# A fourth piece in the stacked operands of the attention scores, 128 rows in place of 96

## The chip, the cores and the metric

The kernel runs on one core of one Trainium2 chip. The metric is the device time of the whole kernel in microseconds (us), the median of several runs.

## What is computed

The input x is 128 graphs of 128 nodes with 256 features in float32, and adj is one 128 x 128 adjacency matrix with ones on its diagonal. Four residual layers follow on one another, each on h = relu(layernorm(x)): a bilinear attention without softmax, masked and normalised by its norm; an attention with 8 heads of 32 features; a graph attention with a leaky relu and an elu; a maximum over neighbours. The second is the one around the change:

```python
q = (x @ Wq + bq).reshape(b, n, H, HD)
k = (x @ Wk + bk).reshape(b, n, H, HD)
v = (x @ Wv + bv).reshape(b, n, H, HD)
scores = jnp.einsum('bqhd,bkhd->bhqk', q, k) / jnp.sqrt(jnp.float32(HD))
scores = scores + (1.0 - adj)[None, None, :, :] * -1000000000.0
attn = jax.nn.softmax(scores, axis=-1)
out = jnp.einsum('bhqk,bkhd->bqhd', attn, v).reshape(b, n, d)
return out @ Wo + bo
```

## The kernel before, in words

**Groups and the pipeline.** The 128 graphs are taken in 32 groups of 4. The program is fully unrolled into 37 iterations; in iteration i the engines work on six groups at once, g0 to g5 (group i down to group i - 5), each at another stage of the four layers. Every engine has a function `iteration` in which the order of its steps is written out by hand (PE L614, ScalarE L813, VectorE L1151, POOL L1333, the DMA queue SP L402). Engines wait for each other by semaphores only.

**Precision by parts.** Large products are made of float16 parts: a value is its high part plus its low part, and `product` (L462) makes three matmuls, high with high, high with low, low with high. They accumulate in PSUM.

**The score operands.** A head has only 32 features, so for the scores the parts are stacked along the rows instead, and one matmul does all the products. Q^T and K^T of a group come out of PE as two halves m = 0, 1 of 128 features (4 heads) by 512 columns (4 graphs x 128 nodes). ScalarE writes the high part and VectorE the low part into `q` and `k` (L207, one tile each, [P, C, 2, COLS]; L736, L728, L991, L984). The heads must be moved to other partitions, and this is done by way of DRAM, all on the one DMA queue of SP: `spill` (L363) writes both parts of a half, 256 KB, to `q_spill` or `k_spill` in DRAM, and `stack` (L371) waits until this has landed and reads it back piece by piece, one DMA of 128 KB for each entry of Q_PARTS or K_PARTS (L73, L74), each into 32 rows of `q_stack` or `k_stack` (L209). A `spill` also waits until the stack of the group before has been read.

**The scores.** `scores(g, u)` (L537, matmul L544) is one of eight units of a group, u = 4 m + b: four matmuls (4 heads) of STACK rows, 128 stationary and 128 moving columns, into the PSUM bank S. With b = 0 PE first waits for all pieces of the half, of k and of q (L541, L542). VectorE takes the maxima from S (L1008), ScalarE the exponentials (L752), POOL normalises (L1313), PE turns the probabilities (L553) and weighs the values (L566).

**The order on SP.** An iteration of SP is this, strictly in order, so a wait holds all that is behind it:

```python
stack_queries(g2, 0)
spill_keys(g2, 1)
store(g5, 0)
stack_keys(g2, 1)
spill_queries(g2, 1)
load(i.ahead(1), 0)
stack_queries(g2, 1)
spill_keys(g1, 0)
spill_queries(g1, 0)
stack_keys(g1, 0)
```

`store` (L359) waits for POOL's last operation on a finished group (L1321). The half m = 0 is used by PE in `scores(g2, 0)`, near the end of an iteration; the half m = 1 in `scores(g3, 4)` of the next iteration, where PE's order is

```python
project_out(g4, 0)
layer2(g5, 7)
turn_probs(g3, 0)

scores(g3, 4)
layer2(g5, 8)
```

`layer2(g5, 7)` is L598, `layer2(g5, 8)` is L603; the latter reads att2T, which ScalarE copies out of PSUM (L690).

Of the kernel before, what the change touches and what calls it, by code (L numbers as in the profile page):

```python
# [69 lines left out]

Q_PARTS = (0, 0, 1)  # L73
K_PARTS = (0, 1, 0)  # L74
STACK = len(Q_PARTS) * HD


# [35 lines left out]
def counts(value):  # L113

    return value > 0
# [21 lines left out]
def build(nc, x, adj, w0q, w0k, w0v, w1q, b1q, w1k, b1k, w1v, b1v, w1o, b1o, w2, a2, beta2, b3, out):  # L137
    ctx = ExitStack()
    with ctx:
# [210 lines left out]
        def _(sp):  # L350
# [12 lines left out]
            def spill(g, m, parts, spills, spilled, stacked, drained):  # L363

                sp.wait_ge(R1[m].drained.sem, R1[m].drained.at(g, drained))

                if counts(g.ahead(-1).times(16 * len(Q_PARTS))):
                    sp.wait_ge(stacked[m], g.ahead(-1).times(16 * len(Q_PARTS)))
                sp.dma_start(spills[g.parity][m], parts[:, m]).then_inc(spilled[m], 16)

            def stack(g, m, spills, pieces, stacks, spilled, stacked):  # L371


                sp.wait_ge(spilled[m], g.times(16, 16))
                for r, part in enumerate(pieces):
                    sp.dma_start(stacks[g.parity][r * HD:(r + 1) * HD, m * HQ:(m + 1) * HQ, :],
                                 spills[g.parity][m].rearrange("(h d) i n -> i d h n", h=HQ)[part])\
                        .then_inc(stacked[m], 16)
# [9 lines left out]
            @for_group  # L388
            def stack_keys(g, m):
                stack(g, m, k_spill, K_PARTS, k_stack, k_spilled, k_stacked)  # L390

            @for_group
            def stack_queries(g, m):
                stack(g, m, q_spill, Q_PARTS, q_stack, q_spilled, q_stacked)

# [25 lines left out]
        def _(pe):  # L421
# [115 lines left out]
            def scores(g, u):  # L537
                m, b = divmod(u, GB)
                fill(S, g, u)
                if b == 0:  # L540
                    pe.wait_ge(k_stacked[m], g.times(16 * len(K_PARTS), 16 * len(K_PARTS)))  # L541
                    pe.wait_ge(q_stacked[m], g.times(16 * len(Q_PARTS), 16 * len(Q_PARTS)))  # L542
                for h in range(HQ):
# [841 lines left out]
```

## Time and profile before

| | |
|---|---|
| median of 3 runs | 1399.07 us |
| lowest and highest run | 1394.84, 1400.23 us |
| the profiled execution's own time | 1401.42 us |
| its span, first to last instruction | 1399.6 us |
| mean granted clock of TensorE | 0.963 of 2.4 GHz |
| instructions | 34715 |
| moved by the DMA queue of SP | 120.04 MB in 111280 packets |

A profile shows one execution. Its views used here are: the page with the busy time of each engine; windows, the same for a stretch of time; groups of instructions by line and form, with the mean duration in ns and the idle time of the engine just before them, put down to what ended it ("issue" is time in which nothing that the profile shows was waited for); the waits, who waited for whom; the timeline; and the chain of waits, which goes back from the last instruction to whatever released each step. PE is TensorE's matmuls, PEld its weight loads, DVE is VectorE, ACT is ScalarE, POOL is GpSimd, SPq is the queue of SyncE that issues the DMAs. A form such as 96x128 is partitions by elements.

### The profile page before, as it was taken

The numbers are of one execution on the slowest core, as the hardware profiler recorded it, in microseconds if no ns is written. First come the engines' busy times: TensorE is split into PE (matmuls) and PEld (weight loads), VectorE is DVE, ScalarE is ACT, GpSimd is POOL, SyncE is SP. The second block draws the span as 40 slices with busy tenths as digits, with TensorE's granted clock in tenths as the row PEclk, the third lists the DMA queues.
The fourth block names the chain that finished last, engine by engine and source line by source line (L and its number), as shares of the span: only waits on it lengthen the run. The fifth ranks groups of instructions, "written<-read, shape, count | busy, mean of one in ns | idle before, by whom it ended". The sixth has DMA issues, their size and how long they took to land.

```text
span 1399.6 us, 34715 instructions
## 1 busy us (share of the span) xinstructions
PE 1293.3 (92%) x11029; PEld 924.0 (66%) x11029; DVE 1177.3 (84%) x4880; ACT 1070.1 (76%) x3545; POOL 900.4 (64%) x1355
## 2 busy tenths in 40 slices
PE   3689999999999999999999999999999999998653
PEld 2356777777777777777777777777777777765421
DVE  3457899999999999999999999999999999987542
ACT  3147888888888888888888888888888888887622
POOL 1236687666776777767667677776767777864521
PEclk9699999999999999999999999999999999999965
DMA  3033233223332333322332233322333233322000
GB/s 103 16 91 99 85 106 106 77 76 107 107 100 76 107 99 107 98 77 85 107 106 91 85 103 103 106 87 78 95 106 107 81 94 99 92 92 80 27 16 15
DMA packets 111460, 122.24 MB, mean 87 GB/s; under 512 B 10544, under 2 KB 94768, under 8 KB 111280
## 3 DMA queue, kind: packets, MB, share of 16 engines
q1 hardware_dynamic: 111280, 120.04, 28.3%
q8 instruction: 89, 1.46, 0.5%
q14 instruction: 91, 0.75, 0.2%
HBM read 69.67 MB, written 50.33 MB: 86 GB/s over the span
## 4 chain that ended last, share of the span: by engine, by line
PE 83%; issue 4%; DVE 4%; POOL 3%; ACT 3%; DMA 1%; SPq 1%; POOLq 0%; DVEq 0%; ACTq 0%
PE R L466 38%; PE PT L553 8%; PE PV L566 6%; PE R L459 6%; PE O L466 5%; PE S L544 5%; PE R L603 4%; PE R L610 4%; PE R L508 4%; PE R L503 2%; ACT hp L690 1%; PE R L586 1%; PE R L598 1%; POOL probs L1313 1%; POOL xhat L1243 1%
## 5 line engine op out<-in xcount | busy, mean ns | idle before, releaser
L752 ACT ACTIVATE probs<-scores,negmax 128x128 f32<-128x128 f32 x1024 | 395.6, 393 | 6.6 <-DVE negmax L1008 6.6
L1313 POOL TENSOR_TENSOR probs<-probs,rsums 128x512 f32<-128x512 f32 x256 | 277.4, 1089 | 111.4 <-DVE rsums L1018 110.8
L1008 DVE CUSTOM_DVE_ANT_0 scores<-S,mask 128x128 f32<-128x128 f32 x1024 | 234.8, 286 | 10.8 <-PE S L544 6.6
L1243 POOL TENSOR_SCALAR xhat<-x,negmean,rstd 128x256 f32<-128x256 f32 x384 | 232.0, 616 | 10.7
L752 ACT ACTIVATION_READ_ACCUMULATOR probs<-scores,negmax 128x1 f32 x1024 | 197.5, 193 | 0.0
L916 DVE BATCH_NORM_STATS2 stats<-x 128x6 f32<-128x256 f32 x512 | 185.8, 415 | 9.4 <-DMA x<-in_x 5.0
L553 PE MATMUL PT<-ident,probs 128*128 128x128 f32 x1024 | 159.2, 278 | 4.0 <-ACT probsT L690 4.0
L696 ACT ACTIVATE hT_high<-R 128x512 f16<-128x512 f32 x192 | 110.6, 591 | 59.6 <-PE R L459 58.4
L910 DVE SCALAR_TENSOR_TENSOR hT_low<-R,hT_high 128x512 f16<-128x512 f32 x192 | 128.7, 684 | 30.1 <-ACT hT_high L696 26.1
L1303 POOL TENSOR_TENSOR relsq<-relT 128x512 f32<-128x512 f32 x32 | 33.3, 1040 | 184.7 <-DVE relT L949 184.7
L459 PE MATMUL R<-ident,xhat 128*128 128x128 f32 x768 | 122.4, 284 | 20.1 <-DVE hT_low L910 8.2
L553 PEld LDWEIGHTS PT<-ident,probs 128*128 128x128 f32 x1024 | 116.7, 142 | 30.0 <-issue 13.1
L1235 POOL TENSOR_TENSOR rstd<-veps,minus_half 128x4 f32<-128x4 f32 x128 | 129.3, 1010 | 0.0
L690 ACT ACTIVATE probsT<-PT 128x512 f32<-128x512 f32 x192 | 112.8, 588 | 5.6 <-PE PT L553 1.1
L459 PEld LDWEIGHTS R<-ident,xhat 128*128 128x128 f32 x768 | 87.5, 144 | 31.7 <-issue 19.0
L566 PE MATMUL PV<-probsT,v 128*32 128x128 f32 x2048 | 103.4, 285 | 0.5 <-DVE probsT L905 0.4
L544 PE MATMUL S<-k_stack,q_stack 96*128 96x128 f16 x1024 | 101.0, 221 | 0.5 <-DMA q_stack<-q_spill 0.5
L544 PEld LDWEIGHTS S<-k_stack,q_stack 96*128 96x128 f16 x1024 | 68.5, 98 | 47.3 <-issue 45.0
L690 ACT ACTIVATE hp<-R,hp_unscale 128x258 f32<-128x258 f32 x128 | 60.5, 472 | 36.6 <-PE R L466 34.6
L610 PE MATMUL R<-h,adj_T 128*128 128x512 f32 x128 | 73.3, 657 | 14.6 <-ACT h L705 12.9
L1008 DVE DVE_READ_ACCUMULATOR2_ANT negmax<- 128x1 f32 x1024 | 85.2, 83 | 0.0
L566 PEld LDWEIGHTS PV<-probsT,v 128*32 128x32 f32 x2048 | 42.4, 108 | 62.7 <-issue 52.2
(177 smaller groups left out, 3773.4 us busy)
## 6 DMA issues: line engine op xcount, KB each, us to landing
k_stack<-k_spill SPq DMA_DIRECT2D x192, 128.0 KB, 3.1
q_stack<-q_spill SPq DMA_DIRECT2D x192, 128.0 KB, 2.8
x<-in_x SPq DMA_DIRECT2D x32, 512.0 KB, 5.3
k_spill<-k SPq DMA_DIRECT2D x64, 256.0 KB, 2.6
q_spill<-q SPq DMA_DIRECT2D x64, 256.0 KB, 3.1
out<-x SPq DMA_DIRECT2D x32, 512.0 KB, 3.3
x<-in_L_gnn_Wq SPq DMA_DIRECT2D x2, 256.0 KB, 4.8
x<-in_L_gnn_Wk SPq DMA_DIRECT2D x2, 256.0 KB, 5.0
```

What stands on the lines that cost most here:

```text
L459: last = transpose(bank.tensor[:, b * N:(b + 1) * N], src[:, b, c * P:(c + 1) * P], ident[:])
L466: last = mm(dst, lhsT(i, c), rhs(j, c), start=(n == 0), stop=(n == len(steps) - 1))
L544: last = mm(S.tensor[:, h * N:(h + 1) * N], q_stack[g.parity][:, m * HQ + h, b * N:(b + 1) * N], k_stack[g.parity][:, m * HQ + h, b * N:(b ...
L553: last = transpose(PT.tensor[:, h * N:(h + 1) * N], probs[:, u % 4, h, :], ident[:])
L566: last = mm(PV.tensor[h * HD:(h + 1) * HD, b * N:(b + 1) * N], v1[g.parity][:, b, m * P + h * HD:m * P + (h + 1) * HD], probsT[:, u % 2, h ...
L690: activation(dst, bank.tensor[:] if src is None else src, func, **kw)\
L752: last = activation(probs[:, u % 4, h, :], scores1[:, u % 2, h, :], ACT.Exp, scale=-1.0, bias=negmax[:, u, h:h + 1], accum_out=sums[:, u, ...
L916: v.bn_stats(stats[n][:, b, :], src[:, b, :]).then_inc(stats_done[n].sem, 1)
L1008: last = v.tensor_tensor_reduce(scores1[:, u % 2, h, :], S.tensor[:, h * N:(h + 1) * N], mask1[:], -1.0, BIG, ALU.add, ALU.min, negmax[:, ...
L1235: p.tensor_tensor(rstd[n][:], veps[n][:], minus_half[:], ALU.pow).then_inc(ln_small[n].sem, 1)
L1243: p.tensor_scalar(dst[:, b, :], src[:, b, :], negmean[n][:, b:b + 1], rstd[n][:, b:b + 1], ALU.add, ALU.mult).then_inc(ready.sem, 1)
L1313: p.tensor_tensor(probs[:, u % 4, :, :], probs[:, u % 4, :, :], rsums[:, u, :].unsqueeze(2).to_broadcast([P, HQ, N]), ALU.mult)\
```

## The change

The stacks get a fourth piece each: Q_PARTS names which part of q (0 high, 1 low) goes into each 32 rows, K_PARTS the same for k, so the pairs were high-high, high-low, low-high, and low-low is added.

```diff
-Q_PARTS = (0, 0, 1)
-K_PARTS = (0, 1, 0)
+Q_PARTS = (0, 0, 1, 1)
+K_PARTS = (0, 1, 0, 1)
 STACK = len(Q_PARTS) * HD
```

From the same tuples follow the height of the stacks (STACK, 96 before and 128 after), the number of DMAs in `stack`, and the semaphore values that `spill` and `scores` wait for. Nothing else is changed; the order of the steps is the same on every engine.

## Rows read from the trace of the kernel before

**Rows 1.** The page: busy time, share of the span and instructions of each engine

```profile
PE 1293.3 (92%) x11029; PEld 924.0 (66%) x11029; DVE 1177.3 (84%) x4880; ACT 1070.1 (76%) x3545; POOL 900.4 (64%) x1355
```

**Rows 2.** Last q_stack piece (SP), its us to landing, S start: groups 3 and 30

```profile
204.68 0.43 SPq L376 DMA_DIRECT2D q_stack<-q_spill  x1
...
q_stack<-q_spill SPq DMA_DIRECT2D x1, 128.0 KB, 3.1
...
208.18 0.33 PE L544 MATMUL S<-k_stack,q_stack 96*128 96x128 f16 x3
...
1257.86 0.43 SPq L376 DMA_DIRECT2D q_stack<-q_spill  x1
...
q_stack<-q_spill SPq DMA_DIRECT2D x1, 128.0 KB, 2.6
...
1261.20 0.28 PE L544 MATMUL S<-k_stack,q_stack 96*128 96x128 f16 x2
```

**Rows 3.** Windows: stretch, length, busy per engine, then PE clock, DMA share, GB/s

```profile
700.00:739.00 39.00, 38.84 (x346) 28.31 (x345) 36.19 (x152) 32.96 (x111) 28.16 (x43) 1.00 0.32 96
```

**Rows 4.** Groups by form, 160 to 1290 us: PE and PEld (idle before, releasers last)

```profile
L553 PEld LDWEIGHTS PT<-ident,probs 128*128 128x128 f32 x924 | 104.8, 141 | 24.6 <-issue 11.7 <-ACT probsT L690 1.7
...
L544 PEld LDWEIGHTS S<-k_stack,q_stack 96*128 96x128 f16 x926 | 61.8, 97 | 43.2 <-issue 41.7
...
L603 PEld LDWEIGHTS R<-hp,att2T 128*128 128x128 f32 x232 | 39.4, 190 | 8.7 <-ACT att2T L690 5.0 <-DVE x L1080 0.6
...
L566 PEld LDWEIGHTS PV<-probsT,v 128*32 128x32 f32 x1856 | 38.4, 108 | 56.6 <-issue 49.2 <-DVE probsT L905 1.5
...
L466 PEld LDWEIGHTS R<-hT_high,t_high 128*128 128x128 f16 x224 | 21.9, 98 | 3.3
...
L544 PE MATMUL S<-k_stack,q_stack 96*128 96x128 f16 x925 | 91.2, 221 | 0.5 <-DMA q_stack<-q_spill 0.5
...
L466 PE MATMUL R<-hT_high,t_high 128*128 128x128 f16 x224 | 39.0, 219 | 0.0
```

**Rows 5.** Chain of waits, 740 to 780 us (start, us, what); then one VectorE timeline row

```profile
741.54 1.86 POOL x L1321 x4
...
743.42 0.40 SPq L361
...
744.41 0.95 SPq L376
...
745.40 0.47 SPq L376
...
745.97 5.26 DMA q_spill<-q
...
751.60 0.43 SPq L376
...
752.08 2.60 DMA q_stack<-q_spill
754.68 0.14 issue
...
743.44 0.74 DVE L993 SCALAR_TENSOR_TENSOR q<-R,bq_scaled,q 128x512 f16<-128x512 f32 x1
```

**Rows 6.** Windows at 707 and 712 us; GB/s in 40 slices of 704.4 to 712.6

```profile
707.00:708.00 1.00, 1.00 (x8) 0.63 (x7) 0.97 (x3) 1.00 (x7) 1.00 (x2) 1.00 1.04 290
...
712.00:713.00 1.00, 1.00 (x6) 0.39 (x4) 1.00 (x7) 1.00 (x7) 1.00 (x2) 1.00 0.59 180
...
GB/s 0 0 0 0 80 345 345 345 355 340 305 180 205 300 340 245 340 180 120 275 315 335 360 340 100 115 110 105 160 260 385 375 365 300 245 165 55 10 130 300
```

**Rows 7.** The same for half m = 0 of group 15 (timelines of SP and PE)

```profile
654.26 0.43 SPq L376 DMA_DIRECT2D q_stack<-q_spill  x1
...
658.87 0.34 PE L544 MATMUL S<-k_stack,q_stack 96*128 96x128 f16 x3
```

**Rows 8.** PE timeline, ramp, behind the first score step

```profile
85.96 0.91 PE L508 MATMUL R<-v,relT 128*128 128x256 f32 x3 [0.74 <-DVE x L970]
```

## The prediction

> **What bounds the kernel now.** I read the page first: TensorE is busy 92% of the span, VectorE 84%, ScalarE 76% [rows 1]. Then a window of one iteration in the steady part: from the score step of group 3, S at 208.18, to the same step of group 30, at 1261.20, are 27 iterations of 39.00 us [rows 2], and in one of them PE is busy for 38.84 us at granted clock 1.00 (2.4 GHz) while the DMA engines have a share of 0.32 [rows 3]. So PE's own stream of work is the bound, what does not delay PE costs nothing, and whatever makes PE stand still for a moment is paid in full unless a later wait of PE absorbs it.
>
> Next, does anything wait for what the change touches? In the groups of the steady part PE's S waited for q_stack for 0.5 us in all [rows 4]. That looks like nothing, but it says that the transfer is just in time. The chain of waits around 750 us shows the whole path, and it is the key of this prediction: the last POOL x4 operation, the store of the output, three k_stack pieces, the q_spill issue, 5.26 us until it has landed, three q_stack pieces, 2.60 us until the last has landed, then S (the step `scores(g3, 4)`), for which PE stood idle [rows 5]. All of it is one queue, SP's, in program order. VectorE had freed q long before: its q operation ended at 743.44 + 0.74 = 744.18 [rows 5] and SP got to the spill at 745.97, and so it is in each steady group. SP's own issuing sets that time, not VectorE.
>
> **The change part by part.**
>
> *The matmuls.* 1024 score matmuls and their weight loads go from 96 to 128 rows. The weight load of 96x128 f16 takes 97 ns and the matmul 221; with 128 rows in the same form, hT_high with t_high, it is 98 and 219 [rows 4]. Same columns, same type: I cost this edit at nothing. These rows bound it at +1 and -2 ns each, 1 to 2 us in all either way.
>
> *The DMAs.* Each stack gets a fourth piece, so 32 groups x 2 halves x 2 tensors = 128 further issues of 128 KB, 16.8 MB on 120. Per iteration that is 4 x 128 KB, with DMA idle two thirds of the time; bandwidth on the whole is no concern. What counts is where they stand in SP's queue, for each half m.
>
> *Half m = 1.* The fourth k_stack piece stands ahead of the q_spill issue, the fourth q_stack piece behind the three that S waits for. A piece costs SP its issue: the third k_stack piece 0.47 us, a q_stack piece 0.43, and each 0.04 or 0.05 to the next [rows 5]. The two together put the last landing 0.51 + 0.47 = 0.98, say 1.0 us, later. The other way to price it gives nearly the same: the DMA engines are full at 707 us (share 1.04 at 290 GB/s) [rows 6], and 131 KB at 290 GB/s is 0.45 us, 0.9 for two. Bounds: below, two pieces at the 345 to 355 GB/s of the store's first slices [rows 6], 0.75 us; above, a k piece that is pushed back as the second one is now, 0.95 + 0.04, and a q piece of 0.47, 1.46 us [rows 5]. I take 1.0, since the third k piece is nearest to a fourth.
>
> The spare time: in group 3 the last q_stack piece is issued at 204.68 and lands 3.1 us later, S starts at 208.18, which leaves 0.40; in group 30, 1257.86 + 2.6 against 1261.20, 0.74 [rows 2]. Groups 3 to 30 read in this way, with S set on the 39.00 us grid where it was late, have -0.33 to 1.42 us of spare time, mean 0.68. From a landing that S waited for, 754.68, to S pass 0.14 us [rows 5], in the quickest group 0.13. And a small part of a delay is absorbed: the next step of PE, the weight loads of L603, waits for ScalarE's att2T 5.0 us over some 29 iterations, 0.17 each [rows 4]; I take 0.2. So a group costs 1.0 + 0.13 - 0.20 - its spare time, where positive. Over the 28 groups: 16 fall short, by 0.59 us on average, 9.5 us. Of that the kernel before already pays 0.4 (0.5 us of waiting [rows 4], less what was absorbed). Steady part: +9.1 us. Since store, POOL and DVE all follow PE's order, they move with it, and the shortfall comes anew in each iteration.
>
> *Half m = 0.* The same two pieces stand ahead of `scores(g2, 0)`. The tightest of the 28: the last piece issued at 654.26 and 2.6 us to landing as in group 30, S at 658.87, so 2.0 us spare [rows 7], against 1.0. Costed at nothing; what covers it are the scores' own predecessors on PE, and with under 1.1 us of spare time it would cost the difference.
>
> *What else is queued behind.* On SP the x load moves by 0.5 us, the k_spill behind `stack_queries` by 1.0. Neither has a waiter in these rows: the load is for the next iteration, the spills for a stack 30 us later. The buffers' waits on stacked pieces count one piece more and are met long before.
>
> *The ramp and the end.* In group 0 the landing at m = 0 has hardly any spare time, but PE behind that S waits 0.74 us for VectorE's x, until 85.96 [rows 8], so of 1.0 about 0.3 remain; at m = 1 I take 0.4 more. Sum 0.7 us, between 0 and 2. The last group has over 2 us spare and nothing behind it.
>
> **The sum.** 9.1 + 0.7 = 9.8 us. The profiled execution took 1401.42 us for its span of 1399.6, and would take 1411.2. The median of the runs is 1399.07, 2.35 below it, and the addition is the same: 1408.9 us, 0.7% more.
>
> **A rule against the rows.** The rows show a piece that costs SP 0.43 to 0.95 us of issue and the ring 0.45 us at 290 GB/s. [...]
>
> **The rivals.**
>
> B, only the bytes count. The issues hide behind the full rings, and the landings move by the bytes alone, 0.75 us at 350 GB/s. Then 13 groups fall short by 0.45 us, 5.8 us, less the 0.4 paid now, plus 0.5 for the ramp: 1405.0 us. For it: the rings are full just when the k pieces are issued. Against it: the q_stack pieces are issued in a stretch at 0.59 share, 180 GB/s [rows 6], where SP's issuing is the slower one. [...]
>
> C, the queue pushes back. The fourth k piece takes 0.95 us like the second; with 1.46 us nearly all 28 groups fall short, 20 us, and the time is about 1420. For it: the second piece takes 0.95 in each steady iteration, so something in the queue does hold an issue back. Against it: the third takes 0.47 again.
>
> D, faster. A partly filled array is what costs the scores their entry: ahead of S the weight loads sit idle for "issue", 41.7 us over the steady part [rows 4]. If 96 rows are its cause, 128 rows give all of it back, and with the added DMAs the time is 1399 - 42 + 10 = 1367 us; it decides from the point where 17 of the 42 us are PE's time. Against it: the loads of L566, 128 rows and 32 columns, have 49.2 us of it and those of L553, 128 rows and 128 columns, 11.7 [rows 4], so it is not the 96 rows that make it; and PE itself stood idle for only 0.5 us ahead of S [rows 4].
>
> That the change does not do what it says can be left out: row count, piece count and semaphore targets all come from the two tuples.
>
> **How the numbers follow.** About 0.5% (7 us) is what a measurement here can tell from no change. A 0.57, B 0.25, C 0.15, D 0.03. B is within 0.5%, and so is the lower edge of A (0.05): same 0.30. The rest of A, 0.52, and C give slower 0.67; D is faster, 0.03. The range goes from no cost at all, 1399, since the spare time of A is fractions of a microsecond and could be a little larger on another execution, to C with a ramp of 1 us, 1421; outside lie D and the tails of B and C.
>
> **What would show it.** Right: rows with 128*128 for S at 98 and about 219 ns; four pieces in each stack, k at 2.5 us and q at 1.7 us; PE's S waiting for q_stack in some 16 groups and for about 10 us; a period near 39.3 us; the chain of waits going through q_spill and q_stack many times. Wrong if S's waits on q_stack stay under 2 us while the period holds at 39.00 (B, or less), if the k pieces take 3 us (C), or if S's issue idle time falls (D).

## The result, and the profile after

The changed kernel takes 1411.94 us (median of 7 runs), the kernel before 1399.19 us in 7 runs beside it. The ratio is 1.0084, 95% interval 1.0063 to 1.0105: by the ratio 11.8 us slower (the two medians lie 12.75 us apart), and clear of the noise. The profiled execution took 1411.94 us with a span of 1410.1.

The page of the changed kernel: span, busy times, granted clock, the queue of SP, and the shares of the chain that ended last.

```profile
span 1410.1 us, 34843 instructions
...
PE 1288.0 (91%) x11029; PEld 920.4 (65%) x11029; DVE 1178.0 (84%) x4880; ACT 1069.7 (76%) x3545; POOL 900.6 (64%) x1355
...
PEclk7799999999999999999999999999999999999955
...
q1 hardware_dynamic: 129712, 136.82, 33.9%
...
PE 46%; POOL 16%; DMA 12%; DVE 8%; SPq 7%; issue 7%; ACT 2%; DVEq 0%; POOLq 0%; ACTq 0%
```

TensorE, VectorE, ScalarE and GpSimd have the same number of instructions as before [rows 1]; the 128 more in all (34843 against 34715) are the added DMA issues on SP. TensorE is even busy for a little less time, 1288.0 us against 1293.3. What differs is the chain: 12% of it is now DMA and 7% SP, and it goes through `q_spill<-q` and `q_stack<-q_spill`, where before 83% of it was PE and 1% each DMA and SP. The chain passes a q_stack landing 24 times; in the kernel before it did so twice.

The window of an iteration, the score groups between 160 and 1290 us on PE (mean ns, then the idle time before), the weight loads, and the wait itself:

```profile
700.00:739.50 39.50, 38.76 (x347) 28.19 (x345) 36.20 (x153) 32.94 (x111) 28.17 (x42) 1.00 0.36 108
```

```profile
L544 PE MATMUL S<-k_stack,q_stack 128*128 128x128 f16 x916 | 89.9, 221 | 15.9 <-DMA q_stack<-q_spill 15.8
```

```profile
L544 PEld LDWEIGHTS S<-k_stack,q_stack 128*128 128x128 f16 x916 | 59.4, 98 | 61.4 <-issue 59.9 <-DVE negmax L1008 0.2
L603 PEld LDWEIGHTS R<-hp,att2T 128*128 128x128 f32 x232 | 39.5, 190 | 4.5 <-ACT att2T L690 0.8 <-DVE x L1080 0.6
...
L566 PEld LDWEIGHTS PV<-probsT,v 128*32 128x32 f32 x1832 | 37.8, 108 | 55.8 <-issue 48.6 <-DVE probsT L905 1.2 <-ACT probsT L690 0.2
```

```profile
PE S L544 <- DMA q_stack<-q_spill: 15.8, 23, 2.0
```

S and its weight loads now have 128 rows and take 221 and 98 ns; 221 and 97 was the time of 96 rows [rows 4]. What grew is the idle time ahead of S, from 0.5 to 15.8 us. And the wait of L603 for att2T, 5.0 us before [rows 4], is down to 0.8: that is the small part of the delay that is absorbed. "Issue" ahead of S's weight loads went from 41.7 to 59.9 us over the same stretch; it is the same waiting seen from the weight-load side: ahead of the first load of `scores(g3, 4)` the idle time of groups 3 to 30 went from 1.4 to 21.0 us, and ahead of all other loads of S it hardly moved (40.4 and 39.4).

The S of group 3 and of group 30 (timeline of PE):

```profile
205.52 0.38 PE L544 MATMUL S<-k_stack,q_stack 128*128 128x128 f16 x4 [0.37 <-DMA q_stack<-q_spill]
...
1271.87 0.38 PE L544 MATMUL S<-k_stack,q_stack 128*128 128x128 f16 x4 [0.16 <-DMA q_stack<-q_spill]
```

1271.87 - 205.52 over 27 iterations is 39.49 us for one (called the period from here on), against 39.00 [rows 2]. So the steady part costs 13.3 us. A second profile of the kernel before (see The ramp) has a period of 39.04; against that one it is 12.2 us, so a period is known to some 0.04 us and the steady part to about 1 us. The span grew by 10.5: the ramp up to group 3's S was 2.7 us shorter in this execution (205.52 against 208.18), and the end the same to 0.2 us.

The chain of waits through the same place as in [rows 5], one group:

```profile
744.01 1.86 POOL x L1321 x4
745.89 0.40 SPq L361
...
746.34 0.50 SPq L376
...
746.88 0.95 SPq L376
...
747.88 0.50 SPq L376
...
748.41 0.43 SPq L376
...
748.95 5.34 DMA q_spill<-q
754.30 0.31 SPq L376
...
754.65 0.43 SPq L376
...
755.13 0.43 SPq L376
...
755.60 2.81 DMA q_stack<-q_spill
758.41 0.14 issue
758.54 0.38 PE S L544 x4
```

Four k_stack pieces at 746.34 to 748.84, the q_spill lands 5.34 us after its issue, four q_stack pieces, 2.81 us until the last has landed, and PE starts S 0.14 us after that. In the kernel before, this S was one of the few that waited. Averaged over groups 3 to 30, from the issue rows and the landing records, from the store's issue to

| | before | after |
|---|---|---|
| the q_spill issue | 2.57 us | 3.05 us |
| the q_spill landed | 6.30 | 6.94 |
| the end of q_stack's last issue | 7.69 | 8.84 |
| the last q_stack piece landed | 10.28 | 11.51 |
| S | 10.99 | 11.65 |

The path grew by 1.23 us. Of it 0.56 went into the spare time between landing and S (0.71 to 0.15), 0.66 moved S, and 0.17 of that came back before the next store (28.01 to 27.84 us from S to it), which leaves the 0.49 us of an iteration.

### The profile page after: what moved, and what is told of

It reads as the page before. It is cut to its first block, busy times and chain, and to the rows that moved or that the text cites. A ratio compares the mean times of both kernels' runs of the same rounds, so it can differ in the third digit from the quotient of the medians.

```text
span 1410.1 us, 34843 instructions
## 1 busy us (share of the span) xinstructions
PE 1288.0 (91%) x11029; PEld 920.4 (65%) x11029; DVE 1178.0 (84%) x4880; ACT 1069.7 (76%) x3545; POOL 900.6 (64%) x1355
## 3 DMA queue, kind: packets, MB, share of 16 engines
q8 instruction: 89, 1.46, 0.4%
## 4 chain that ended last, share of the span: by engine, by line
PE 46%; POOL 16%; DMA 12%; DVE 8%; SPq 7%; issue 7%; ACT 2%; DVEq 0%; POOLq 0%; ACTq 0%
PE R L466 24%; DMA q_spill<-q 7%; SPq L376 6%; DMA q_stack<-q_spill 5%; POOL probs L1313 5%; PE R L603 4%; PE PT L553 4%; POOL xhat L1243 4%; PE O L466 3%; POOL x L1321 3%; PE R L610 3%; DVE scores L1008 2%; PE S L544 2%; PE PV L566 2%; PE R L459 2%
## 5 line engine op out<-in xcount | busy, mean ns | idle before, releaser
L544 PE MATMUL S<-k_stack,q_stack 128*128 128x128 f16 x1024 | 100.7, 221 | 17.2 <-DMA q_stack<-q_spill 17.0
L544 PEld LDWEIGHTS S<-k_stack,q_stack 128*128 128x128 f16 x1024 | 66.6, 98 | 67.8 <-issue 64.8
L782 ACT ACTIVATE e_z<-R 128x512 f32<-128x512 f32 x64 | 38.2, 597 | 71.2 <-PE R L603 71.2
```

Source lines behind the costliest of these rows:

```text
L544: last = mm(S.tensor[:, h * N:(h + 1) * N], q_stack[g.parity][:, m * HQ + h, b * N:(b + 1) * N], k_stack[g.parity][:, m * HQ + h, b * N:(b ...
```

## The experiments

"Path" is the average from the store's issue to the last q_stack landing of half 1, read as above. Ratios are to the kernel before.

Seven of the kernels (rows128, dma4, k4, q4, m0_only, m1_only, thin4) are the kernel before with the edit below. The stacks are 128 rows high in all of them. `pieces_of` names the pieces that `stack` loads for a half m of group n, the semaphore values follow from it, and the score matmuls take the first ROWS rows. With ROWS = 96 a fourth piece is loaded where said, but no matmul reads it. The edits further down show only what differs.

```diff
-STACK = len(Q_PARTS) * HD
+Q4_PARTS = (0, 0, 1, 1)
+K4_PARTS = (0, 1, 0, 1)
+STACK = 4 * HD
+ROWS = 96
...
+def pieces_of(which, m, n):
+    full, three = (K4_PARTS, K_PARTS) if which == "k" else (Q4_PARTS, Q_PARTS)
...
-                for r, part in enumerate(pieces):
+                for r, part in enumerate(pieces_of(which, m, g.n)):
```

### The rows without the DMAs

The fourth piece is loaded for the first two groups only, one for each buffer.

```diff
+ROWS = 128
...
+    return full if n < 2 else three
```

> The matmuls of 128 rows alone: the stacks are 128 rows high and the score matmuls take all of them, but the fourth piece is loaded only for the first two groups (one for each buffer); later groups load three pieces and the low-low rows keep what those two left there, so the added product is that of old data. The path theory (the added pieces lengthen the one queue's path from the store to the last q_stack landing, which is 11.5 us in the changed kernel against 10.3 before) expects no cost: ratio to before within 0.3% of 1, period of the steady part 39.0 us, waits of S on q_stack near 0.5 us, S 98 and 221 ns. The rival that taller operands cost TensorE time expects a good part of the 12.7 us here, PE busy above 38.84 us in an iteration.

Measured: 0.9988, interval 0.9973 to 1.0003, median 1399.17 us. Period 39.03 us, path 10.26 us, 1.3 us of S waiting for q_stack. One iteration, and the group of S:

```profile
700.00:739.00 39.00, 38.84 (x347) 28.29 (x345) 36.18 (x152) 32.99 (x111) 28.24 (x43) 1.00 0.32 96
```

```profile
L556 PE MATMUL S<-k_stack,q_stack 128*128 128x128 f16 x928 | 91.1, 221 | 1.4 <-DMA q_stack<-q_spill 1.3
```

```profile
L556 PEld LDWEIGHTS S<-k_stack,q_stack 128*128 128x128 f16 x928 | 61.6, 98 | 44.3 <-issue 42.9
```

PE is busy for 38.84 us in 39.00, as before, and S takes 221 ns. The taller operands cost nothing that can be measured. They give nothing back either: "issue" ahead of the weight loads is 42.9 us, against 41.7 [rows 4].

### The DMAs without the rows

```diff
+ROWS = 96
...
+    return full if True else three
```

> The DMAs alone: all four pieces are loaded for every stack, but the matmuls take only rows 0 to 95, so the low-low product is left out as before. The path theory expects all of the change: ratio 1.006 to 1.010, period 39.4 to 39.6 us, waits of S on q_stack 14 to 18 us in the steady part. The rival that the rows cost time expects less than the changed kernel by what the rows cost.

Measured: 1.0077, interval 1.0050 to 1.0103, median 1411.60 us; period 39.52, path 11.48, 14.1 us of waiting, though no matmul reads the added pieces. All of the change is here, as far as can be measured.

### One tensor at a time

k4 has the first of these lines, q4 the second:

```diff
+    return full if which == "k" else three
...
+    return full if which == "q" else three
```

> Fourth piece for k only, both halves, matmuls of 96 rows (low-low left out, the piece is not read). Path theory: the q_spill goes out 0.49 us later and perhaps lands 0.1 to 0.2 us later still, so the path grows by 0.5 to 0.65 us and the steady part by 3 to 5 us, since small delays meet the spare time of most groups: ratio 1.002 to 1.004. Bytes theory (the load on the DMA engines as a whole costs the time): half of the change, 6 us, ratio 1.0045.

> Fourth piece for q only, both halves, matmuls of 96 rows (low-low left out, the piece is not read). Path theory: 0.5 to 0.6 us later by the one issue, steady part 3 to 4 us longer, ratio 1.002 to 1.003, and k4 and q4 together less than the change, since the spare time is used up only once. Bytes theory: 6 us, ratio 1.0045, and the two add up to the change.

Measured: k4 1.0003 (0.9985 to 1.0022), period 39.06 us, path 10.81; q4 1.0027 (1.0011 to 1.0043), period 39.23, path 11.05. The path grows by 0.53 and by 0.77 us, together 1.30, about the 1.23 of both at once. The periods grow by 0.06 (hardly more than the 0.04 by which two profiles of the kernel before differ) and 0.23, together 0.29, where both at once give 0.49. So the delays add up and their cost does not: the first half microsecond goes mostly into spare time. k4 cost less than I expected, and the theory that the bytes as such are the cost is wrong for it: half of the added bytes, and no difference that can be measured. q4's ratio came out as expected, its path did not: 0.5 to 0.6 us were to come from the one issue. The end of the last issue moved by 0.48 us, and from there to the landing it took 2.87 us in place of 2.59. No run says what those further 0.28 us are.

### One half at a time

m0_only has the first line, m1_only the second:

```diff
+    return full if m == 0 else three
...
+    return full if m == 1 else three
```

> Fourth piece of k and of q for the half m = 0 only, matmuls of 96 rows (low-low left out). Half of the added DMAs and bytes, but on the half whose S has at least 2.0 us to spare. Path theory: no cost, ratio within 0.3% of 1, period 39.0 us, waits of S on q_stack near 0.5 us as before. Bytes theory: half of the change, 6 us, ratio 1.0045.

> Fourth piece of k and of q for the half m = 1 only, matmuls of 96 rows (low-low left out). Path theory: all of the change, ratio 1.006 to 1.010, period 39.4 to 39.6 us. Bytes theory: half of it, 1.0045.

Measured: m0_only 0.9999 (0.9989 to 1.0009), path 10.35 us; m1_only 1.0104 (1.0090 to 1.0119), period 39.47, path 11.47. The same number of DMAs and the same bytes cost nothing on one half and everything on the other. This settles the place. The ratio of m1_only, from 5 runs, lies a little above both the expected 1.010 and dma4's; the period of its profile, 39.47, is no longer than dma4's, so where the difference comes from is not shown.

### Issue or bytes

All fourth pieces are loaded, as in dma4, but with 64 of their 512 columns:

```diff
+                    wide = COLS if r < 3 else 64
...
-                    sp.dma_start(stacks[g.parity][r * HD:(r + 1) * HD, m * HQ:(m + 1) * HQ, :],
...
+                    sp.dma_start(stacks[g.parity][r * HD:(r + 1) * HD, m * HQ:(m + 1) * HQ, 0:wide],
```

> Fourth pieces in all stacks as in dma4 (matmuls of 96 rows, low-low left out), but each fourth piece copies only 64 of its 512 columns: as many DMAs and packets, an eighth of the bytes. If the issue on the SP queue is the price: store to last landing 11.2 to 11.5 us and a period of 39.35 to 39.5 us, ratio 1.006 to 1.009. If the bytes in the DMA engines are the price: the path grows by under 0.3 us and the period stays under 39.1 us.

Measured: 1.0030 (1.0014 to 1.0047), period 39.15 us, path 10.96: between the two theories of the expectation. The chain of waits of one iteration (start, us, what):

```profile
745.61 0.50 SPq L389
...
746.16 0.95 SPq L389
...
747.15 0.49 SPq L389
...
747.68 0.43 SPq L389
...
748.21 4.80 DMA q_spill<-q
...
753.03 0.31 SPq L389
...
753.39 0.43 SPq L389
...
753.86 0.43 SPq L389
...
754.34 2.29 DMA q_stack<-q_spill
```

A fourth piece with an eighth of the bytes costs SP the same: 0.43 us at 747.68. The averages say where it counts. The q_spill is issued at 3.05 us after the store as in the changed kernel, but it has landed at 6.36, as in the kernel before (6.30), not at 6.94. The issue of the k piece is hidden, since the spill then waits behind bytes; its bytes are what moves the landing, by 0.6 us. With q it is mostly the other way: with hardly any bytes in the fourth piece, the pieces still go out 0.47 us longer (from the spill's landing to the end of the last issue), and the landing follows.

### The order on the queue

One exchange, in the changed kernel (swap4) and in the kernel before (swap3):

```diff
-                stack_keys(g2, 1)
                 spill_queries(g2, 1)
+                stack_keys(g2, 1)
                 load(i.ahead(1), 0)
```

> The changed kernel with one exchange in the order of the SP queue: the spill of q's half 1 is issued ahead of the k_stack pieces of half 1, not behind them. All pieces, bytes and matmuls are as in the changed kernel. Path theory: the four k pieces (2.6 us of issuing) leave the path, which becomes 9 us or less; S waits for q_stack for under 0.3 us, the period is 39.0 us, ratio to the kernel before 0.997 to 1.002. Bytes theory: as slow as the changed kernel, 1.008.

> The kernel before (three pieces, 96 rows) with the same exchange. Path theory: the path goes from 10.3 to about 8.2 us, the few waits of S on q_stack (0.5 us) go away, and the time is 0 to 1 us shorter: ratio 0.998 to 1.001.

Measured: swap4 1.0094 (1.0074 to 1.0114), as slow as the changed kernel; swap3 0.9998 (0.9988 to 1.0009). My expectation of swap4 failed. The q_spill went out 2.3 us earlier (0.74 us after the store, as soon as VectorE's operation on q had ended), and the path still took 11.12 us where 9 us or less were expected. swap3's path is 9.98 us, not 8.2, with 4.10 us from the end of the last issue to the landing against 2.59 in the kernel before: the same thing with three pieces, only that it fits into the spare time. The profile of swap4 has a period of 39.27 us, which accounts for 7.3 us of its cost; by the ratio it is 13 us. Where the rest lies in the other executions is not shown.

Lines of swap4's chain, from SP and the last landing, and windows (share and GB/s are the last two numbers):

```profile
749.41 0.33 SPq L369
...
752.33 0.43 SPq L356
...
755.15 6.01 DMA q_stack<-q_spill
```

```profile
755.00:756.00 1.00, 1.00 (x12) 0.98 (x12) 0.90 (x5) 1.00 (x4) 1.00 (x1) 1.00 1.10 369
...
758.00:759.00 1.00, 1.00 (x11) 0.83 (x10) 1.00 (x4) 0.56 (x2) 0.00 (x0) 1.00 0.63 100
759.00:760.00 1.00, 0.77 (x8) 0.53 (x5) 1.00 (x4) 0.60 (x1) 0.08 (x1) 1.00 0.15 28
760.00:761.00 1.00, 0.00 (x0) 0.00 (x0) 1.00 (x2) 0.00 (x0) 0.96 (x1) 1.00 0.05 15
```

The last q_stack piece, issued at 755.15, takes 6.01 us to land, 4.59 on average after the end of its issue against 2.66. By then the queue has given the DMA engines the store, the spill, four k pieces and the x load, and they are full at 755. In the last two microseconds they work at a share of 0.15 and 0.05, on average 2.4 and 0.8 of the 16, while S waits for the last of the packets. It looks as if bytes ahead of the last pieces had taken the place of the issues on the path.

If that was right, taking bytes away from ahead of q's pieces had to bring it down. On top of swap4:

```diff
                 stack_keys(g2, 1)
-                load(i.ahead(1), 0)
                 stack_queries(g2, 1)
+                load(i.ahead(1), 0)
```

> swap4 with one more exchange: the load of the next x (512 KB) is issued behind q's four pieces of half 1, not ahead of them. Same pieces, bytes and matmuls. Theory formed after swap4 (what sets the last q_stack landing there is the backlog of bytes that the DMA engines have ahead of the q pieces: from the end of q's last issue to its landing 4.59 us in swap4 against 2.66 in the changed kernel): with 512 KB less ahead of them, about 1.8 us at 290 GB/s, that time falls below 3.6 us, the path from the store's issue to the last landing from 11.1 to under 10 us, the period from 39.27 to 39.0 us, and the ratio to the kernel before is 0.998 to 1.002. Rival (the SP queue's issuing, with the k pieces or the load in any order, sets it): the path shortens by the load's one issue, 0.5 us, and the period stays over 39.1 us.

Measured: 0.9992 (0.9979 to 1.0006), median 1399.57 us; period 38.98, path 9.58 us, 3.11 us from the last issue to the landing. No S waits for q_stack. The end of the last issue stayed where it was (6.47 us after the store, 6.53 in swap4), so it is not the load's own issue that was saved: the backlog was the cause.

Last, k's pieces ahead of the store, in the changed kernel:

```diff
-                store(g5, 0)
                 stack_keys(g2, 1)
+                store(g5, 0)
                 spill_queries(g2, 1)
```

> The changed kernel with k's four pieces of half 1 issued ahead of the store instead of behind it, in the time in which the SP queue waits for POOL anyway. Same pieces, bytes and matmuls. Path theory, issues and backlog both: store to last landing falls from 11.5 to about 9 us (2.6 us of issuing and 512 KB leave it), no wait of S on q_stack, period 39.0 us, ratio to the kernel before 0.997 to 1.001; the fourth piece is then free. Theory that bytes on the whole cost the time: 1.008 as the changed kernel.

Measured: 0.9994 (0.9979 to 1.0008), median 1400.49 us; period 38.98, path 9.03 us, no S waits for q_stack. The queue of one iteration (timeline of SP):

```profile
734.67 2.76 SPq L376 DMA_DIRECT2D k_stack<-k_spill  x4
743.23 0.40 SPq L361 DMA_DIRECT2D out<-x  x1
744.02 0.34 SPq L369 DMA_DIRECT2D q_spill<-q  x1
744.40 0.78 SPq L356 DMA_DIRECT2D x<-in_x  x1
747.15 1.74 SPq L376 DMA_DIRECT2D q_stack<-q_spill  x4
```

The k pieces go out at 734.67, while SP would have waited for POOL; behind the store come only the spill, the load and the q pieces. All added pieces are there, at the time of the kernel before. Neither order beats that kernel measurably: at 38.98 us an iteration is PE's own work.

### The ramp

> The kernel before, unchanged, for a second profile. The changed kernel's profile reaches the score step of group 3 at 205.5 us, the first profile of the kernel before at 208.2, m0_only's at 205.8. If the ramp differs from execution to execution, this one lies anywhere between 205 and 209 us and the period is again 39.00; if the change made the ramp shorter, it is again near 208.2 us.

The two stretches of the ramp in the first profile of the kernel before, and in the second one with its S of group 3 (the number ahead of the DMA share is the granted clock):

```profile
0.00:40.00 40.00, 14.61 (x41) 8.35 (x41) 12.87 (x53) 13.18 (x29) 6.67 (x18) 1.00 0.30 90
40.00:85.00 45.00, 32.10 (x179) 20.65 (x180) 19.22 (x48) 8.56 (x14) 11.35 (x19) 0.73 0.16 47
```

```profile
0.00:40.00 40.00, 14.62 (x40) 8.50 (x41) 12.85 (x53) 12.87 (x28) 6.70 (x18) 0.69 0.31 90
40.00:85.00 45.00, 31.03 (x187) 19.93 (x186) 20.82 (x58) 8.91 (x15) 13.00 (x22) 0.82 0.18 49
...
206.60 0.39 PE L544 MATMUL S<-k_stack,q_stack 96*128 96x128 f16 x4
```

This execution reaches group 3 at 206.60 us with the period again near 39.0 (39.04), and took 1398.27. The same program had a granted clock of 1.00 up to 40 us and 0.73 from 40 to 85 us the first time, and 0.69 and 0.82 the second time, a different mix of the levels 1.2 and 2.4 GHz, with no work changed. The other kernels' profiles reach this step between 204.2 and 209.3 us. So two executions of one program differ by 1.6 us here, and the 2.7 us by which the changed kernel's ramp was shorter need no cause in the change; what share the clock has in it is not shown. The ratios, from many executions, average over it.

## Why the prediction was right, and where it was off

- **The matmuls cost nothing**: right. The rows alone give 0.9988 and the same 38.84 us of PE.
- **The half m = 0 costs nothing**: right, 0.9999.
- **The place**: right. The path from the store through k_stack, q_spill and q_stack to `scores(g3, 4)` is what grew, S waiting at its end is what the time went into, and with k's pieces out of that path (earlyk4) the cost is gone.
- **The size of the delay**: 1.0 us forecast, 1.23 measured, inside the bounds of 0.75 and 1.46. I priced both pieces by SP's issue. For q that held in the changed kernel (0.52 us more of issuing, and 0.07 behind it), though in q4 alone another 0.28 us came behind the issue. For k it did not: the issue is hidden and the bytes are the price, 0.64 us until the spill has landed, where I had 0.51. That the two prices are so near each other is luck; the mechanism for k was that of rival B.
- **The spare time and what is absorbed**: the sum over the 28 groups with 1.23 us put in for 1.0 gives 13.5 us, the 0.4 already paid taken off; 13.3 were measured (12.2 against the second profile of the kernel before). With q4's 0.77 it gives 5.3, measured 6.3 (27 x 0.23); with k4's 0.53, 2.4, measured 1.5. The absorbed part was taken as 0.2 and is 0.17. This step carried the forecast.
- **The ramp**: forecast +0.7 us. In the profiled execution it was -2.7, and the spread of executions is larger than either, so this term was not tested.
- **The sum**: +9.8 us forecast, 11.8 measured (0.84% of 1399). The steady part alone was further off, 9.1 against 13.3: the term that was mis-sized is the delay, 1.0 us for 1.23. At 1.0 us the sum has 16 of the 28 groups without spare time and at 1.23 us 23, so 0.23 us more for each makes 4 us in all. That the whole came nearer than the steady part owes something to the ramp and to the spread of the executions.
- **Rival B**, only the bytes count: right about the k piece, wrong about q and about its low price. The Trainium skill, DMA: Bandwidth & Descriptors, section Issuing engines are not separate DMA queues, calls the time to initiate a DMA "usually small relative to the DMA itself". By the trace it is: 0.43 us of issue beside 2.8 us (median) until a q_stack piece has landed. But what an added piece costs a path is another matter: the k piece's issue is hidden behind the backlog, and the q piece's counts in full, 0.47 us even with an eighth of the bytes.
- **Rival C**, the fourth k piece is pushed back: no, it took 0.43 us, and the four together 2.51.
- **Rival D**, partly filled array: no; the rows alone leave PE's time and the "issue" ahead of S's weight loads as they were.

What I said would show it right came out in kind, and larger: waits of S on q_stack of 15.8 us in 23 groups against "some 16 groups and about 10 us", a period of 39.49 against 39.3.

## What to carry to other kernels

A wait of half a microsecond in the list of waits can be the tip of a path that is just in time in every iteration. Measure the spare time of each occurrence, landing against need, before something is added ahead of it: the cost of a delay is the sum of what sticks out over the spare time, so a first small delay is nearly free and the next one is not. On one DMA queue, count for the transfer that is waited for both the issues and the bytes ahead of it; what can go out while the queue would wait anyway, as the k pieces here ahead of the store, was free here.

## What the runs showed that I had not expected

Moving issues off the path did nothing by itself (swap4): the q_spill went out 2.3 us earlier, and the last landing came 0.4 us earlier, since the 128 KB pieces then queued behind 512 KB of k and 512 KB of x. A q_stack piece took from 2.2 us (the quickest of the changed kernel) to 6.8 us (the slowest of swap4) from issue to landing. At the end of such a backlog most of the DMA engines had nothing left to do: two microseconds with a share of 0.15 and 0.05, and 28 and 15 GB/s, while S waited.
